# Attention of a decoder: scores made twice, row maxima carried in by TensorE, one exponential and one maximum instruction per head

### What does this kernel compute?

```python
# first attention: self, banded, |i - j| <= 64
scores = einsum('bhsd,bhtd->bhst', q, k) / sqrt(16)
mask = where(abs(i - j) <= 64, 0.0, -inf)
attn = softmax(scores + mask, axis=-1)
out = einsum('bhst,bhtd->bhsd', attn, v)      # then @ Wd + bd
# second: keys and values from ctx_1024, with a mask given as input
scores = where(mask, -1e9, einsum('bhqd,bhkd->bhqk', q, k) / sqrt(16))
# third: keys and values from ctx_1024, no mask
x = x + attention(layernorm(x), ...)          # around each of the three
```

### What was edited?

Both the scores and their transposes are now computed. A first pass makes the scores (and mask) with queries on the partitions, ten heads ahead, and VectorE takes the row maxima in one instruction per head. Maxima of four heads are negated and split into two bf16 parts, turned by TensorE (8 rows), copied by ScalarE and loaded by DMA as two more rows (97 and 98) of the stacked queries; the stacked keys have ones there. A second pass makes scores, mask and shift with keys on the partitions, and ScalarE's one exponential per head writes the transposed probabilities straight to SBUF: the transposes, their copies and the accumulated row sums are gone. GpSimd adds the two key halves, and one more product by `which` (ones) gives the row sums, spread over the partitions, beside the attended heads in banks 4 and 5. VectorE inverts them there, 128x256, twice per sequence. The value bias is folded into the output bias (a product at the start). Key biases and bf16 roundings of both operands move to ScalarE; differences stay on VectorE (keys) and GpSimd (queries). Each stacking is now two sets of DMAs of 8 heads. The mask is turned once ahead of the second attention. All loops over sequences are unrolled, with constants for the waits; a slot holds one head.

```diff
+        def head_of(i):
+            return 8 * (i // 8) + 2 * (i % 4) + i // 4 % 2
...
+        def slots():
+            return range(-26, H * B + 24)
+        def due(s, offset):
+            t = (s - offset) // H
+            return t if (s - offset) % H == 0 and 0 <= t < B else None
...
+            def row_max(g, i):
+                dve.wait_ge(s_sc, H * g + i + 1)
+                wait_past(dve, s_shp, 2 * HEADS * g - 2 * HEADS + 2 * (i // 4 + 1))
+                src = bank[i % 2]
+                nc.vector.reduce_max(row_top[:, i, :], src[:, 0:TJ * cols].rearrange("p (j k) -> p j k", j=TJ), AX.X).then_inc(s_mx, 1)
+            def shift_parts(g, r):
+                dve.wait_ge(s_mx, H * g + 4 * (r + 1))
+                wait_past(dve, s_sht, HEADS * g + r - 1)
+                top_ = row_top[:, 4 * r:4 * r + 4, :].rearrange("p h j -> p j h")
+                to = shift[:, r % 2]
+                nc.vector.tensor_scalar(to[:, :, 0, :], top_, -1.0, None, ALU.mult).then_inc(s_shp, 1)
+                dve.wait_ge(s_shp, 2 * (HEADS * g + r) + 1)
+                nc.vector.scalar_tensor_tensor(to[:, :, 1, :], top_, -1.0, to[:, :, 0, :], ALU.mult, ALU.subtract).then_inc(s_shp, 1)
+            def normalise_heads(g, f):
+                dve.wait_ge(s_pv, HEADS * g + 2 * f + 2)
+                wait_past(dve, s_on, 2 * g + f)
+                nc.vector.reciprocal(inverse[:], bank[4 + f][:, S:2 * S]).then_inc(s_rc, 1)
+                dve.wait_ge(s_rc, 2 * g + f + 1)
+                wait_past(dve, s_y, g - 1)
+                nc.vector.tensor_tensor(oT[:, g % 2, f, :], inverse[:], bank[4 + f][:, 0:S], ALU.mult).then_inc(s_on, 1)
...
+            for s in slots():
+                ahead = s + AHEAD
+                if 0 <= ahead < H * B:
+                    row_max(base + ahead // H, ahead % H)
+                for r in range(HEADS):
+                    if (t := due(s, 4 * r - 7)) is not None:
+                        shift_parts(base + t, r)
+                if (t := due(s, -25)) is not None:
+                    normalise_tokens(t)
+                if (t := due(s, -17)) is not None:
+                    key_rest(base + t, 0)
+                if (t := due(s, -16)) is not None:
+                    key_rest(base + t, 1)
+                for f in range(DH):
+                    if (t := due(s, 12 + 8 * f)) is not None:
+                        normalise_heads(base + t, f)
+                if (t := due(s, 22)) is not None:
+                    add_residual(base + t, t)
...
+            def query_rest(g, p):
+                pool.wait_ge(s_qpart, NPART * g + 2 * p + 1)
+                if p == 0:
+                    nc.gpsimd.tensor_tensor(qT[:], qT[:], q_part[:, 0], ALU.subtract).then_inc(s_qpart, 1)
+                else:
+                    nc.gpsimd.tensor_tensor(q_part[:, 2], qT[:], q_part[:, 1], ALU.subtract).then_inc(s_qpart, 1)
+            def add_halves(g, i):
+                pool.wait_ge(s_ex, H * g + i + 1)
+                wait_past(pool, s_pv, HEADS * g + i // 4 - 1)
+                nc.gpsimd.tensor_tensor(psums[:, i % 8, :], probsT[:, i % 8, 0, :], probsT[:, i % 8, 1, :], ALU.add).then_inc(s_ps, 1)
+            pool.wait_ge(s_bo, L + 1)
+            for s in slots():
+                if 0 <= s < H * B:
+                    add_halves(base + s // H, s % H)
+                if (t := due(s, -24)) is not None:
+                    add_bias(t)
+                if (t := due(s, -18)) is not None:
+                    query_rest(base + t, 0)
+                if (t := due(s, -16)) is not None:
+                    query_rest(base + t, 1)
...
+            def stack(g, f, parts):
+                if 0 in parts:
+                    wait_past(sp, s_s2, H * (g - 2) + 8 * f + 8)
+                for t in parts:
+                    for stack_, part, terms, split in ((kS, k_part, K_TERM, s_kpart), (qS, q_part, Q_TERM, s_qpart)):
+                        sp.wait_ge(split, NPART * g + (1, 3, 4)[t])
+                        for i, term in enumerate(terms):
+                            if term == t:
+                                sp.dma_start(stack_[16 * i:16 * i + 16, g % 2, 8 * f:8 * f + 8], part[:, t, f, :]).then_inc(s_stk[f], 16)
+            def load_shifts(g, r):
+                f, s = r // 2, r % 2
+                sp.wait_ge(s_shc, HEADS * g + r + 1)
+                sp.dma_start(qS[STACK:SHIFTED, g % 2, 8 * f + s:8 * f + 8:2, :], shift_rows[:, r % 2, :]).then_inc(s_shd, 16)
...
-            def scores(b, i, par):
-                wait_past(pe, s_ex, at(b, RSTEP, TJ * users(i), base * RSTEP))
-                sbank, slot_ = bank[SCORES[i]], slot_of(ORDER[i])
+            def scores(g, i):
+                if i % 8 == 0:
+                    pe.wait_ge(s_stk[i // 8], NSTACK * (g + 1))
+                wait_past(pe, s_mx, H * g + i - 1)
                 if mask is not None:
-                    nc.tensor.matmul(sbank[:, 0:TJ * cols], identb[:], mask[:, :, 0:cols].rearrange("p j k -> p (j k)"), start=True, stop=False,
+                    nc.tensor.matmul(bank[i % 2][:, 0:TJ * cols], identb[:], mask[:, :, 0:cols].rearrange("p j k -> p (j k)"), start=True, stop=False,
                                      skip_group_check=True)
                 for j in range(TJ):
-                    last = nc.tensor.matmul(sbank[:, j * cols:(j + 1) * cols], qS[0:STACK, par, slot_, j * P:(j + 1) * P],
-                                            kS[0:STACK, par, slot_, span(cols, j)], start=mask is None, stop=True,
+                    last = nc.tensor.matmul(bank[i % 2][:, j * cols:(j + 1) * cols], qS[0:STACK, g % 2, head_of(i), j * P:(j + 1) * P],
+                                            kS[0:STACK, g % 2, head_of(i), span(cols, j)], start=mask is None, stop=True,
                                             skip_group_check=True)
                 last.then_inc(s_sc, 1)
-            def transpose_probs(b, g):
-                pe.wait_ge(s_ex, at(b, RSTEP, TJ * (g + 1), base * RSTEP))
-                wait_past(pe, (s_ptd, s_pta)[g % 2], at(b, H // 2, g // 2, base * H // 2))
+            def scores_across(g, i):
+                if i % 4 == 0:
+                    pe.wait_ge(s_shd, 16 * (HEADS * g + i // 4 + 1))
+                wait_past(pe, s_ex, H * g + i - 1)
+                to = bank[2 + i % 2]
+                if maskT is not None:
+                    nc.tensor.matmul(to[:, 0:TJ * cols], identb[:], maskT[:, :, 0:cols].rearrange("p k q -> p (k q)"), start=True, stop=False,
+                                     skip_group_check=True)
                 for k in range(TJ):
-                    for j in range(TJ):
-                        last = nc.tensor.transpose(bank[2 + g % 2][:, k * S + j * P:k * S + (j + 1) * P],
-                                                   probs[:, g % 4, j, k * P:(k + 1) * P], ident[:])
-                last.then_inc(s_pt, 1)
-            def attend(b, r, par):
+                    last = nc.tensor.matmul(to[:, k * cols:(k + 1) * cols], kS[0:SHIFTED, g % 2, head_of(i), k * P:(k + 1) * P],
+                                            qS[0:SHIFTED, g % 2, head_of(i), span(cols, k)], start=maskT is None, stop=True,
+                                            skip_group_check=True)
+                last.then_inc(s_s2, 1)
...
+            def turn_shifts(g, b, r):
+                to = bank[(6, 7, 6, 7)[r]]
+                pe.wait_ge(s_shp, 2 * (HEADS * g + r + 1))
...
+                for j in range(TJ):
+                    last = nc.tensor.matmul(to[0:8, j * P:(j + 1) * P], shift[:, r % 2, j].rearrange("p t h -> p (t h)"), identb[:],
+                                            start=True, stop=True)
+                last.then_inc(s_sht, 1)
+            def attend(g, r):
                 f, s = r // 2, r % 2
-                pe.wait_ge(s_ptd, at(b, H // 2, 2 * r + 2, base * H // 2))
-                pe.wait_ge(s_pta, at(b, H // 2, 2 * r + 2, base * H // 2))
+                pe.wait_ge(s_ex, H * g + 4 * (r + 1))
                 if r == 0:
-                    pe.wait_ge(s_vc, at(b, TJ, TJ, base * TJ))
+                    pe.wait_ge(s_vc, g + 1)
                 if s == 0:
+                    wait_past(pe, s_on, 2 * (g - 1) + f + 1)
                 for k in range(TJ):
                     for c in range(4):
-                        last = nc.tensor.matmul(bank[4][32 * c:32 * c + 32, 0:S], va[:, par, k, 4 * f + c, HD * s:HD * s + 32],
-                                                probsT[:, (4 * r + c) % 8, k, :], start=s == 0 and k == 0, stop=s == 1 and k == TJ - 1,
-                                                tile_position=(0, 32 * c), skip_group_check=True)
+                        nc.tensor.matmul(bank[4 + f][32 * c:32 * c + 32, span(cols, k)], va[:, g % 2, k, 4 * f + c, HD * s:HD * s + 32],
+                                         probsT[:, (4 * r + c) % 8, k, span(cols, k)], start=s == 0 and k == 0, stop=False,
```

(219 more changed lines are left out.)

237 lines of the change are left out of this document (102 added, 135 removed).

### Where does the old version spend its time?

The page is one execution under the profiler, slowest core; times in us unless marked ns, Lnnn a source line. Parts: engine busy times, 40 slices in busy tenths (PEclk is TensorE's granted clock), DMA queues, the critical chain, the costliest instruction groups (busy, mean ns, idle before and its releaser), DMA issues.

```text
span 2056.9 us, 32229 instructions
## 1 busy us (share of the span) xinstructions
PE 1680.7 (82%) x10266; PEld 1334.2 (65%) x10297; DVE 1031.9 (50%) x2600; ACT 848.2 (41%) x2805; POOL 281.3 (14%) x278
## 2 busy tenths in 40 slices
PE   1888886888862999937999999999996588877799
PEld 1666664666651666626888788888885465656688
DVE  3677755777761000154544354354442477775444
ACT  1566674676740122102333233233331376675322
POOL 2212202212105011100101011011000212211000
PEclk9899998999965999977999999999998799997799
DMA  7345375355502133340000000000000545340000
GB/s 154 44 55 61 41 195 72 47 62 62 117 8 86 59 123 122 109 130 1 1 1 1 2 1 1 2 1 1 1 1 24 88 53 72 41 56 1 6 15 20
DMA packets 97118, 99.63 MB, mean 48 GB/s; under 512 B 16102, under 2 KB 90531, under 8 KB 96752
## 3 DMA queue, kind: packets, MB, share of 16 engines
q1 hardware_dynamic: 91072, 89.92, 23.8%
q0 software_dynamic: 3072, 7.45, 1.0%
q10 hardware_dynamic: 2864, 0.86, 0.2%
HBM read 42.50 MB, written 18.91 MB: 30 GB/s over the span
## 4 chain that ended last, share of the span: by engine, by line
PE 60%; DVE 17%; ACT 8%; issue 7%; DMA 3%; POOL 2%; SPq 1%; ACTq 1%; DVEq 1%; POOLq 0%
PE bank L918 5%; PE bank L930 5%; PE bank L529 4%; PE bank L491 4%; ACT probs L653 3%; PE bank L1327 3%; PE bank L1535 3%; PE bank L1545 3%; PE bank L1295 3%; DVE neg_max L383 3%; PE bank L545 3%; PE bank L1232 3%; PE bank L1270 2%; PE bank L565 2%; PE bank L518 2%
## 5 line engine op out<-in xcount | busy, mean ns | idle before, releaser
L653 ACT ACTIVATE probs<-bank,neg_max 128x256 f32<-128x256 f32 (+1 forms) x768 | 346.3, 465 | 271.4 <-DVE neg_max L383 267.2
L383 DVE TENSOR_REDUCE neg_max<-bank 128x2 f32<-128x512 f32 (+1 forms) x384 | 241.9, 639 | 190.7 <-PE bank L518 190.4
L529 PE MATMUL bank<-ident,probs 128*128 128x128 f32 x1536 | 248.3, 286 | 93.2 <-ACT probs L653 58.0
L529 PEld LDWEIGHTS bank<-ident,probs 128*128 128x128 f32 x1536 | 180.4, 146 | 129.7 <-ACT probs L653 61.2
L518 PE MATMUL bank<-arena 96*128 96x256 bf16 (+1 forms) x768 | 147.0, 274 | 23.9 <-DMA arena<-q_part 21.6
L653 ACT ACTIVATION_READ_ACCUMULATOR probs<-bank,neg_max 128x1 f32 x768 | 162.1, 211 | 0.0
L1197 POOL TENSOR_TENSOR arena<-arena,ones 128x256 f32<-128x256 f32 x64 | 55.9, 873 | 595.7 <-ACT arena L1418 595.7
L375 DVE COPY arena<-bank 128x512 f32<-128x512 f32 x192 | 130.9, 682 | 6.1 <-PE bank L529 5.6
L1232 PE MATMUL bank<-ctxs,arena 128*128 128x256 f32 (+1 forms) x512 | 121.5, 361 | 2.4 <-DVE arena L1114 1.9
L545 PE MATMUL bank<-arena,va 128*32 128x256 f32 x1536 | 115.5, 423 | 2.3 <-ACT arena L641 2.3
L518 PEld LDWEIGHTS bank<-arena 96*128 96x128 bf16 x768 | 75.2, 101 | 63.5 <-ACT probs L653 11.5
(11 more groups left out here) (289 smaller groups left out, 3335.7 us busy)
## 6 DMA issues: line engine op xcount, KB each, us to landing
arena<-k_part SPq DMA_DIRECT2D x144, 128.0 KB, 4.2
arena<-q_part SPq DMA_DIRECT2D x144, 128.0 KB, 6.3
arena<-in_L_ffn_w SPq DMA_DIRECT2D x16, 1024.0 KB, 7.8
xe_rows<-arena SPq DMA_DIRECT2D x16, 257.0 KB, 10.2
arena<-xe_rows SPq DMA_DIRECT2D x16, 257.0 KB, 8.6
out_rows<-arena SPq DMA_DIRECT2D x4, 1024.0 KB, 14.3
ctxs<-in_ctx SPq DMA_DIRECT2D x16, 256.0 KB, 6.7
arena<-out_rows SPq DMA_DIRECT2D x16, 256.0 KB, 5.9
```

Of the source, the lines that this page charges most:

```text
L383: nc.vector.reduce_max(neg_max[:, i, :], bank[SCORES[i]][:, 0:TJ * cols].rearrange("p (j k) -> p j k", j=TJ), AX.X, negate=True).then_inc( ...
L529: last = nc.tensor.transpose(bank[2 + g % 2][:, k * S + j * P:k * S + (j + 1) * P], probs[:, g % 4, j, k * P:(k + 1) * P], ident[:])
L653: nc.scalar.activation(probs[:, i % 4, j, span(cols, j)], bank[SCORES[i]][:, j * cols:(j + 1) * cols], ACT.Exp, bias=neg_max[:, i, j:j + 1 ...
```

### How long did it take before?

| | |
|---|---|
| time, median of 3 (lowest to highest) | 2056.86 us (2052.59 to 2057.33) |
| profiled execution | 2056.86 us |
| span of its trace | 2056.9 us |
| PE busy | 1680.7 us (82%) |
| PEld busy | 1334.2 us (65%) |
| DVE busy | 1031.9 us (50%) |
| ACT busy | 848.2 us (41%) |
| POOL busy | 281.3 us (14%) |
| chain that ended last | PE 60%, DVE 17%, ACT 8%, issue 7%, DMA 3% |

### What was predicted before the run?

The prediction took the loops as TensorE-bound with small bubbles; savings of 2.9, -0.2 and 5.3 us per sequence, times eight, gave 64 us, with longer starts and finer stacking roughly cancelling: 1990 us, between 1945 and 2045.

### Did it help?

Slower: a run takes 3.1% more time than it did.

The kernel became slower: 2119.58 us median (2116.04 to 2125.11, 4 runs) against 2057.1 us before, a ratio of 1.031 (95% interval 1.029 to 1.034). The forecast was 1990 us, faster, between 1945 and 2045.

A forecast was written before the change was run, and what follows sets the result against it.

The forecast's parts named there:

- saves about 64 us in the loops: Three attention loops: savings of 2.9, -0.2 and 5.3 us per sequence, times eight sequences, give 64 us.
- longer starts and finer stacking cancel: Outside the loop sum: bias products, turned mask and written ones roughly cancel with finer stacking; no size given for either.
- wait for no maximum directly: Attention loops: maxima run ten heads ahead, so exponentials do not wait directly for them and TensorE's idle time can go.
- 26.5, 31 and 25.5: Forecast us per sequence in first, second and third loops, taken as TensorE-bound with small bubbles, counting saved spreading of sums.
- forecast as unchanged: Second loop: 31 us per sequence against 30.8 before, a saving of -0.2; TensorE +0.15 us per head.
- Its work hardly shrinks; what can go is idle time: TensorE per head: about -0.03, +0.15 and -0.07 us in loops one to three; idle was 12%, 12% and 18%.
- VectorE's reciprocal over 256 columns: Two per sequence at 1.8 us each, estimated from 342 ns at 32 columns; VectorE stays under 23 us.
- GpSimd's additions: Sixteen additions on GpSimd, said to fit; no time given.
- The prediction's own slow case: VectorE and ScalarE lumps of 2 to 3 us against two score banks stall TensorE; about 2090 us; slower given 0.09.

### Why was the prediction wrong?

The prediction said that the change saves about 64 us in the loops, by taking the exponentials out of the round through maximum, transposes and copies while TensorE's work stays much the same, and that longer starts and finer stacking cancel: 1990 us. Measured were 2119.58 us.

- The main cause of the loss: the loads of the shifts (two rows of row maxima per four heads, which TensorE needs for the second pass) are issued on the same queue as the stacking of queries and keys, behind up to 18 DMAs of 0.64 us of issuing each. At 21 places, seven in each loop, the load was issued 8.9 to 10.6 us after its data was ready, and TensorE went on 1.8 us after the issue. TensorE waited 94 us for shifts in all, and ran slowly behind such a wait (a granted clock of 0.54 for 5.3 us behind one of 5.4 us). With only the second half of the stacking issued behind the shift loads, the kernel took 1988.75 us (0.967 of before); with the order kept and the shift loads on ScalarE's queue, 1986.2 us (0.966). Each removes 131 to 133 us.
- The step that failed is the sentence that the longer starts "and the finer stacking roughly cancel". The finer stacking, 24 DMAs per sequence in place of 12, was put at about nothing, with no price beside it. SyncE's queue was not followed slot by slot (a slot holds one head), though the diff has the order: the second eight heads' stacking in slot 2, the third shift load in slot 4, and slots of under 2 us on the mean against 7.7 us for 12 issues. The trace of before had three such DMAs, of twice the size, in 1.84 us of SyncE's queue.
- With it failed what the sum rests on, that exponentials "wait for no maximum directly": through the shift loads they did wait for the maxima, and that wait, the 94 us above, was not in the sum.
- The starts did not cancel either: everything outside the loops is 26 us longer in the changed kernel (1356 us against 1330 us) and 23 us in the one with the stacking reordered.
- The gain that was forecast for the loops is there once the order is mended, and more: they take 25.3, 28.3 and 25.8 us per sequence, where 26.5, 31 and 25.5 were forecast and 29.4, 30.8 and 30.8 measured before. The second loop, forecast as unchanged, gained 2.5 us a sequence: TensorE ran it at a granted clock of 1.00, 95% busy.
- Its make-up was not as forecast. "Its work hardly shrinks; what can go is idle time", the prediction said of TensorE; of the 93 us by which the three loops shorten between the kernel before and the mended one, 47 are idle time and 46 busy time (626 us before, 580 us after). The granted clock is part of that, 0.94, 0.98 and 0.93 before and 0.99, 1.00 and 0.96 after. How much is clock and how much is shorter work was not tried.
- That 1990 us was within 2 us of the mended kernel is luck, two errors that cancel: the loops saved 93 us, not 64, and the starts cost 23.
- VectorE's reciprocal over 256 columns was estimated at 1.8 us and took 1.748 us; GpSimd's additions, 738 ns each, fit as said. The prediction's own slow case, lumps of work of VectorE and ScalarE that hold TensorE up at the two score banks by 3 us a sequence (72 us in all, 2090 us), is not what made the kernel slow, though the changed kernel's loops, at 30.6, 33.4 and 30.8 us per sequence, come near its 31 to 33: TensorE waits 12.7 us for row maxima in the changed kernel and 11.2 us in the reordered one, all loops together.

The Trainium skill, "DMA: Bandwidth & Descriptors", section "Issuing engines are not separate DMA queues", says that issuing from several engines saves only the time that the issuing sequencer needs, which is usually small beside the transfer. The runs bear out the first half: with the stacking in 128 KB pieces, which filled the DMA engines, a shift load took 4.0 to 5.2 us from issue to use on SyncE's queue and, but for one, 4.0 to 5.4 us on ScalarE's. The second half does not hold here, where a load that is used 1.8 us after its issue stood behind 18 issues of 0.64 us, and saving the wait for them was worth 133 us.

### What carries over to other kernels?

A DMA that closes a short loop between engines must not stand in one queue behind a burst of prefetching, however small the load: write down the queue's order with the issue time of each entry (0.64 us here), and compare the burst with the slack in front of the urgent load. Split the burst around it or give it another queue. Making the burst fewer, larger DMAs did not help here (2098.4 us with 12 DMAs of 128 KB a sequence), and then another queue did not either (2114.85 us), where those pieces kept the DMA engines full. A stall of TensorE also has to be priced with the slow clock behind it: here removing 94 us of waits gave about 130.

### What did the runs show of the hardware?

- The same bytes took the DMA engines more time in 128 KB pieces than in 64 KB pieces. Over the whole span the queue's packets were 15.1% of the engines' time in the changed kernel (133504 packets, 90.33 MB), and 23.0% with the stacking alone put back to 128 KB pieces (92032 packets, 90.31 MB); the kernel before, with 128 KB pieces too, had 23.8% (91072, 89.92 MB). Median landing of the larger pieces was 4.2 to 6.3 us in these two kernels, of the smaller 2.4 us. The destination of a larger piece is twice as long per partition; which of its traits costs the time was not tried. The DMA view of the changed kernel, queue (packets, MB, share) and issues (KB each, us to landing):

```profile
q1 hardware_dynamic: 133504, 90.33, 15.1%
...
arena<-k_part SPq DMA_DIRECT2D x288, 64.0 KB, 2.4
arena<-q_part SPq DMA_DIRECT2D x288, 64.0 KB, 2.4
```

And with 128 KB pieces put back:

```profile
q1 hardware_dynamic: 92032, 90.31, 23.0%
...
arena<-k_part SPq DMA_DIRECT2D x144, 128.0 KB, 4.6
arena<-q_part SPq DMA_DIRECT2D x144, 128.0 KB, 5.6
```

- A load of 4 KB was used 1.8 us after its issue behind pieces of 64 KB, and 4.0 to 5.2 us after it among pieces of 128 KB; with the load on another engine's queue it was again 4.0 to 5.4 us, but for one of 7.2 us.
- After TensorE's wait of 5.4 us its granted clock was 0.54 for 5.3 us. The Trainium skill, "TensorE: Matmul & The Clock Gate", Part 1, has an idle array clocked at 1.2 GHz and a busy one at 2.4 GHz, and the trace agrees: a pair of 256-column products begins 0.43 us after the pair before it behind the stall (1765.16 and 1765.59) and 0.23 us after it once the clock is back (1770.53 and 1770.76).
